# A graph-attention and linear-layer kernel: slots without loops, and s1 spread over the partitions by DMA instead of by matmul

### What does this kernel compute?

```python
# x, adj: 4096x128, 4096x4096 (0/1); in2: 4096x128; a1, a2: 128x1
def gnn(input1, in2, adj, a1, a2):
    e = input1 @ a1 + (in2 @ a2).T
    e = jnp.where(e > 0, e, 0.2 * e)
    att = jnp.where(adj > 0, e, NEG)
    att = jax.nn.softmax(att, axis=1)
    deg = jnp.sum(adj, axis=1, keepdims=True)
    att = 0.1 * (att * deg) + 0.9 * adj
    return att @ in2
x = x + gnn(_layernorm(x), in2, adj, a1, a2)
x = x + _layernorm(x) @ weight.T + bias
```

### Which lines change?

All slots are written out, with no hardware loop. From chunk 2 on, SyncE stores s1 (128 partitions x 2 values) to a row in DRAM, element by element, waits for it, and loads it repeated over the 128 partitions into `s1_bc`; the spread matmuls and ScalarE's copies of them go, except those of chunks 0 and 1. GpSimd works out the row sums before it issues the adjacency load of its slot, and the second layernorm's part ahead of both. ScalarE's copy of the turned tile no longer follows a copy of the spread, and in chunk 1 it comes before the second half of the sign tests. Left out of the diff are hunks in which only the test for an integer index or the loop's argument goes.

```diff
@@ -163,6 +163,7 @@
         s1_stored = [sem(f"s1_stored{b}") for b in range(2)]
         s1_spread = sem("s1_spread")
         s1_ready = sem("s1_ready")
+        s1_landed = [sem(f"s1_landed{b}") for b in range(2)]
         consts_ready = sem("consts_ready")
         ident_zeroed = sem("ident_zeroed")
 
...
@@ -228,31 +229,26 @@
         def cols(tile):
             return slice(tile * P, (tile + 1) * P)
 
-        def run_slots(eng, slot):
-
-            for c in range(BUFS):
-                slot(c, c)
-            with eng.Fori(1, CHUNKS // BUFS - 1) as quad:
-                for k in range(BUFS):
-                    slot(BUFS * quad + k, k)
-            for c in range(CHUNKS - BUFS, CHUNKS):
+        def run_slots(slot):
+
+            for c in range(CHUNKS):
                 slot(c, c % BUFS)
 
         def landed(n, b):
 
-            return 16 * (n // 2 + 1) if isinstance(n, int) else 8 * (n - b) + 16
+            return 16 * (n // 2 + 1)
 
         def adj_in(n, f):
 
-            return 16 * (n // BUFS + 1) if isinstance(n, int) else 4 * (n - f) + 16
+            return 16 * (n // BUFS + 1)
 
         def inner(c):
 
-            return not isinstance(c, int) or c >= 1
+            return c >= 1
 
         def ahead(c, k):
 
-            return not isinstance(c, int) or c + k < CHUNKS
+            return c + k < CHUNKS
 
         def wait_apart(eng, signal, value):
 
...
@@ -271,8 +267,18 @@
         @block.sync
         def _(sp):
             def store_s1(n, b):
-                sp.wait_ge(s1_ready, n + 1)
-                sp.dma_start(s1_rows[n:n + 1, :], s1_bc[b][0:1, :]).then_inc(s1_stored[b], 16)
+                if n < 2:
+                    sp.wait_ge(s1_ready, n + 1)
+                    sp.dma_start(s1_rows[n:n + 1, :], s1_bc[b][0:1, :]).then_inc(s1_stored[b], 16)
+                else:
+                    sp.wait_ge(pre_pool, PRE * n + 3)
+                    sp.dma_start(s1_rows[n].rearrange("(t p) -> p t", p=P), pre_s1[b][:, :],
+                                 allow_slow_non_contiguous=True).then_inc(s1_stored[b], 16)
+
+            def spread_s1(n, b):
+                sp.wait_ge(s1_stored[b], landed(n, b))
+                sp.wait_ge(steep_done, 4 * n - 4)
+                sp.dma_start(s1_bc[b][:, :], s1_rows[n].partition_broadcast(P)).then_inc(s1_landed[b], 16)
 
             sp.dma_start(a2_bc, a2.partition_broadcast(P)).then_inc(a2_landed, 16)
             sp.dma_start(in2_f[:, 0:QJ, :], in2[:, 0]).then_inc(in2_landed[0], 16)
...
@@ -303,6 +309,7 @@
                     sp.dma_start(out[c - 2], o_buf[b]).then_inc(out_stored[b], 16)
                 if c + 2 < CHUNKS:
                     store_s1(c + 2, b)
+                    spread_s1(c + 2, b)
             sp.wait_ge(out_ready, CHUNKS - 1)
             sp.dma_start(out[CHUNKS - 2], o_buf[CHUNKS % 2]).then_inc(out_stored[CHUNKS % 2], 16)
             last = (CHUNKS - 1) % 2
...
@@ -350,9 +357,9 @@
                                         ALU.pow).then_inc(pre_pool, 1)
                 pool.wait_ge(pre_pool, PRE * n + 2)
                 pool.wait_ge(pre_scaled, n + 1)
-                if not isinstance(n, int) or n >= 2:
+                if n >= 2:
                     pool.wait_ge(ac_ready, n - 1)
-                    pool.wait_ge(s1_spread, n - 1)
+                    pool.wait_ge(s1_stored[b], landed(n, b) - 16)
                 nc.gpsimd.tensor_tensor(pre_s1[b][:, :], pre_dot[b][:, :], pre_rstd[b][:, :],
                                         ALU.mult).then_inc(pre_pool, 1)
 
...
@@ -421,14 +428,15 @@
 
             for c in range(CHUNKS):
                 b = c % 2
+                if c >= 1:
+                    post(c - 1, 1 - b)
+                if c + 2 < CHUNKS:
+                    row_sums(c + 2, b)
                 if c + BUFS < CHUNKS:
                     pool.wait_ge(y_done, 2 * c + 2)
                     pool.wait_ge(minus_ready, 4 * c + 4)
                     load_adj(c + BUFS)
-                if c >= 1:
-                    post(c - 1, 1 - b)
                 if c + 2 < CHUNKS:
-                    row_sums(c + 2, b)
                     factors(c + 2, b, False)
             post(CHUNKS - 1, (CHUNKS - 1) % 2)
             with pool.If(range_left(pool) != 0):
...
@@ -469,10 +477,6 @@
             def copy_spread(n, b):
 
                 act.wait_ge(s1_spread, n + 1)
-                if not isinstance(n, int) or n >= 2:
-                    act.wait_ge(steep_done, 4 * n - 4)
-                    act.wait_ge(plus_ready, 4 * n - 4)
-                    act.wait_ge(s1_stored[b], landed(n, b) - 16)
                 nc.scalar.activation(s1_bc[b][:, :], spread_ps, ACT.Copy).then_inc(s1_ready, 1)
 
             def copy_turned(n):
...
@@ -526,15 +530,21 @@
                 b = f % 2
                 def prepare(q):
                     if ahead(c, 1):
-                        if q == 0:
-                            act.wait_ge(s1_ready, c + 2)
+                        if q == 0 and c == 0:
+                            act.wait_ge(s1_ready, 2)
+                        elif q == 0:
+                            act.wait_ge(s1_landed[1 - b], landed(c - 1, 1 - b))
                         sign_tests(c + 1, q, 1 - b)
 
 
-                order = [0, 1, "first", "second", 2, 3] if isinstance(c, int) and c < 2 else \
-                    [0, 1, "first", 2, 3, "second"]
+                order = [0, 1, "first", "second", 2, 3, "copies"] if c == 0 else \
+                    [0, 1, "first", "second", "copies", 2, 3] if c == 1 else \
+                    [0, 1, "first", 2, 3, "second", "copies"]
                 for step in order:
-                    if step == "first":
+                    if step == "copies":
+                        if inner(c):
+                            copy_turned(c - 1)
+                    elif step == "first":
                         numerator(c, 0, b)
                     elif step == "second":
                         numerator(c, 1, b)
...
@@ -542,12 +552,8 @@
                         prepare(step)
                     if step == 3 and ahead(c, 1):
                         exps(c + 1, 1 - b)
-                if ahead(c, 2):
-                    copy_spread(c + 2, b)
-                if inner(c):
-                    copy_turned(c - 1)
-
-            run_slots(act, slot)
+
+            run_slots(slot)
             copy_turned(CHUNKS - 1)
             with act.If(range_left(act) != 0):
                 with act.Fori(0, CHUNKS) as n:
...
@@ -570,10 +576,8 @@
             def spread(n, b):
 
                 pe.wait_ge(pre_pool, PRE * n + 3)
-                if not isinstance(n, int) or n >= 1:
+                if n >= 1:
                     pe.wait_ge(s1_ready, n)
-                if not isinstance(n, int) or n >= 4:
-                    pe.wait_ge(out_ready, n - 3)
                 for t in range(TILES):
                     ins = nc.tensor.matmul(spread_ps[:, cols(t)], pre_s1[b][:, t:t + 1].to_broadcast([P, P]),
                                            ident[:, :], start=True, stop=True)
...
@@ -581,10 +585,10 @@
 
             def linear(n):
                 pe.wait_ge(xnt_ready, n + 1)
-                pe.wait_ge(s1_ready, n + 4 if not isinstance(n, int) else min(n + 4, CHUNKS))
+                pe.wait_ge(s1_ready, 2)
                 if inner(n):
                     pe.wait_ge(out_ready, n)
-                if isinstance(n, int) and n == RANGE_AT:
+                if n == RANGE_AT:
                     pe.wait_ge(range_step, 5)
                     nc.tensor.matmul(outside_ps, range_col[:, 6:7], ones[:, 0:1],
                                      start=True, stop=True).then_inc(outside_summed, 1)
...
@@ -668,16 +672,13 @@
             masked_quarter(0, 3)
             y_quarter(2, 2)
             y_quarter(2, 3)
-            spread(2, 0)
-
             def slot(c, f):
                 b = f % 2
                 if not inner(c):
                     return
-                if isinstance(c, int) and c == 1:
+                if c == 1:
                     for q in range(QUARTERS):
                         masked_quarter(1, q)
-                    spread(3, 1)
                     pe.wait_ge(ffn_w_landed, 32)
                     turn(0)
                 else:
...
@@ -685,8 +686,6 @@
                         pe.wait_ge(tile_left, 2 * c + t - 1)
                         product(acc_u[t], plus[b], w_u, t, plus_ready, c).then_inc(u_done, 1)
                         if t == 1:
-                            if ahead(c, 2):
-                                spread(c + 2, b)
                             turn(c - 1)
                         product(acc_v[t], minus[b], w_v, t, minus_ready, c).then_inc(tile_done, 1)
                 if ahead(c, 2):
...
```

More of the change, by code:

```diff
@@ L448, in sign_tests @@
                 h = q % 2
-                if q >= 2 or not isinstance(n, int) or n >= 1:
+                if q >= 2 or n >= 1:
                     act.wait_ge(plus_ready, 4 * n + q - 1)
@@ L696, in slot @@
```

(16 more changed lines are left out.)

### What did one profiled run look like?

How to read it: one execution, slowest core, us unless ns; L and a number is a source line. 1 busy time by engine, 2 the same in 40 slices (tenths; PEclk the granted TensorE clock), 3 DMA queues, 4 the chain that set the end, 5 groups by cost and what they waited for, 6 DMA issues and landing times.

```text
span 403.7 us, 9169 instructions
## 1 busy us (share of the span) xinstructions
PE 368.8 (91%) x3237; PEld 319.9 (79%) x3237; DVE 311.4 (77%) x790; ACT 251.2 (62%) x638; POOL 152.0 (38%) x255
## 2 busy tenths in 40 slices
PE   0579999879999999999999599999999999999992
PEld 0368878678888888888888488888888888888881
DVE  3989788899796886959595764968869595968873
ACT  2499998787676492919376094764929293765100
POOL 1787051735353624243353503536341331500101
PEclk9999999999999999999999899999999999999997
DMA  6999996938565629091835608357290000000000
GB/s 208 253 213 215 219 180 117 202 69 182 110 141 108 140 60 190 29 190 48 154 82 119 134 15 164 71 103 145 55 196 26 15 15 2 13 3 15 13 2 29
DMA packets 17358, 42.84 MB, mean 106 GB/s; under 512 B 1936, under 2 KB 8608, under 8 KB 17312
## 3 DMA queue, kind: packets, MB, share of 16 engines
q0 software_dynamic: 9216, 33.56, 43.1%
q1 hardware_dynamic: 8096, 8.67, 6.8%
HBM read 73.66 MB, written 2.11 MB: 188 GB/s over the span
## 4 chain that ended last, share of the span: by engine, by line
PE 76%; ACT 11%; DVE 6%; issue 3%; DMA 2%; POOL 1%; SPq 0%; POOLq 0%; DVEq 0%; ACTq 0%
PE acc_u L598 25%; PE acc_v L598 25%; PE acc_y L598 22%; ACT steep L453 6%; ACT minus L506 2%; PE small L592 2%; DMA plus<-in 2%; PE small L578 1%; DVE plus L879 1%; DVE plus L756 1%; ACT weights_u L492 1%; PE turned L567 1%; ACT weights_v L498 1%; DVE minus L759 1%; POOL adj_all L339 0%
## 5 line engine op out<-in xcount | busy, mean ns | idle before, releaser
L453 ACT ACTIVATE steep<-s_bc,steep_s 128x256 bf16<-128x256 f32 x512 | 208.0, 496 | 11.5 <-DVE plus L756 11.4
L598 PE MATMUL acc_u<-weights_u,plus 128*128 128x258 f16 x1024 | 122.1, 275 | 5.6 <-issue 4.2
L598 PE MATMUL acc_y<-weights_y,adj_all 128*128 128x258 f16 x1024 | 121.1, 275 | 3.0 <-DVE lin L777 2.5
L598 PE MATMUL acc_v<-weights_v,minus 128*128 128x258 f16 x1024 | 120.3, 273 | 0.0
L598 PEld LDWEIGHTS acc_u<-weights_u,plus 128*128 128x128 bf16 x1024 | 100.3, 98 | 22.0 <-issue 4.8
L598 PEld LDWEIGHTS acc_y<-weights_y,adj_all 128*128 128x128 bf16 x1024 | 100.2, 98 | 18.7 <-DVE lin L777 2.8
L598 PEld LDWEIGHTS acc_v<-weights_v,minus 128*128 128x128 bf16 x1024 | 99.9, 98 | 14.4
L466 ACT ACTIVATE num<-acc_u,ac 128x129 f32<-128x129 f32 x32 | 11.5, 363 | 113.7 <-PE acc_u L598 113.7
L759 DVE TENSOR_TENSOR minus<-adj_all,plus 128x2048 bf16<-128x2048 bf16 x64 | 78.4, 1225 | 2.2
L756 DVE TENSOR_TENSOR plus<-adj_all,steep 128x2048 bf16<-128x2048 bf16 x64 | 78.5, 1226 | 0.9 <-ACT steep L453 0.9
L339 POOL DMA_DIRECT2D adj_all<-adj x64 | 36.0, 580 | 106.0 <-DVE minus L759 97.4
(11 more groups left out here) (78 smaller groups left out, 242.3 us busy)
## 6 DMA issues: line engine op xcount, KB each, us to landing
adj_all<-adj POOLq DMA_DIRECT2D x64, 512.0 KB, 8.9
plus<-in SPq DMA_DIRECT2D x4, 512.0 KB, 7.2
x_pre<-x SPq DMA_DIRECT2D x16, 128.0 KB, 2.1
x_res<-x SPq DMA_DIRECT2D x16, 128.0 KB, 2.2
out<-late SPq DMA_DIRECT2D x16, 128.0 KB, 5.2
s_rows<-s_bc SPq DMA_DIRECT2D x16, 1.0 KB
steep<-a SPq DMA_DIRECT2D x1, 64.0 KB, 3.1
a_bc<-a SPq DMA_DIRECT2D x1, 64.0 KB, 5.0
```

Source lines behind the costliest of these rows:

```text
L453: ins = nc.scalar.activation(steep[:, h, k, :], s1_bc[b][:, :], ACT.Relu, bias=steep_s2[:, jt:jt + 1], scale=STEEP)
L598: ins = nc.tensor.matmul(acc[:, 0:2 * WC], left[:, jt, cols(t)], right[:, jt, :, :].rearrange("p a b -> p (a b)"), start=(jt == 0), stop=( ...
```

### What were the times without the change?

| what | value |
|---|---|
| times of three runs | 406.33, 408.13 (median), 408.9 us |
| profiled execution: its own time, its span | 405.57 us, 403.7 us |
| busy share of TensorE, VectorE, ScalarE, GpSimd | 91%, 77%, 62%, 38% |
| mean granted TensorE clock | 0.989 of full speed |
| chain that ended last, by engine | TensorE 76%, ScalarE 11%, VectorE 6%, issue 3%, DMA 2% |
| issue to landing: 512 KB of adj, 128 KB of x, 128 KB of the output | 8.9, 2.1, 5.2 us |

### Did it help?

Run time went down by 2.6%.

The changed kernel takes 397.35 us (median of four runs, 395.88 to 398.74), the kernel before 408.02 us on the same chip: ratio 0.9743, 95% interval 0.9688 to 0.9798. It is faster by 10.7 us, inside the range given, 4.4 us above the point. The profiled execution took 398.74 us, its span 396.9 us, against 405.57 and 403.7. Every time and ratio in this document is of fast executions unless it says otherwise: one that takes over 1.5% more than the fastest of the same kernel is left out.

A forecast was written before the change was run, and what follows sets the result against it. TensorE was taken to set the time; gains of 1.6 + 5.3 + 2.6 + 5.8 = 15.3 us off 408.1 gave 392.8, so 393 us was predicted, between 388 and 400.

The forecast's parts named there:

- a late first landing: In chunk 3, s1 arriving late could take back some of the predicted gain; no size was given.
- TensorE bounds the kernel, so what leaves its order is time: TensorE's blocks run without a gap in a middle chunk; every wait removed is time, unless something new becomes late.
- The loop's jump back costs 5.8 us: Before acc_u of chunk 8: straight code removes the 4.18 us gap and the slower block (5.39 against 3.74 us).
- 1.6 us at chunk 1's spread and 2.6 us at the first linear step: Second removed spread: 0.55 us plus 1.02 us before it; first linear step: 2.60 us wait for ScalarE's tile copy goes.
- Twelve spreads, 5.3 us: On TensorE, the other twelve of 14 removed spreads save 0.45 us each, 5.3 us in all.
- Store plus load of s1 take 5 to 12 us: The way of s1 through DRAM, judged from an x load (2.1 us) and an output store (5.2 us).
- even with the adjacency load: The 5 to 12 us for s1's store plus load was to hold with the adjacency load issued beside them.
- 18 us of slack before VectorE notices: Row sums end at 204.32; ScalarE can start sign tests at 222.4, 18 us later, before VectorE's mask is late.
- The rival (a round trip of over 18 us, waits in every chunk, 419 us): Slow 256-element store behind the adjacency load; TensorE stalls 2 us in 13 chunks, about 419 us; slower: chance 0.05.

### Why the sum was too large: the stored elements took back 6.9 us

The main cause of the faster time: TensorE sets the time, and three stops left its order. Writing out the slots alone gave 6.3 us (406.97 to 400.66). The orders of GpSimd and ScalarE gave 5.0 us more (395.69 with s1 still spread by matmul). The third, the spread matmuls, is worth 5.2 us (390.46 with s1 stored in pairs of 8 bytes), but not in the kernel as changed: its stores of 256 single elements landed so late that 6.9 us were lost (397.35 against 390.46; 6.6 us by the ratios to the kernel before on each chip). So all of the 10.7 us that were measured come from the loops and the orders (11.3 us by themselves), and the way of s1 through DRAM, which the change is named for, gave nothing: the kernel without it measured 0.9706 of the kernel before (0.9671 to 0.9742), with it 0.9743 (0.9688 to 0.9798).

The prediction's gains were sound: it summed 15.3 us, and the three parts measured 6.3, 5.0 and 5.2. What it lacked was the loss. It said that a late first landing could take some back, and put no size to it in the sum; the measured time lies 4.4 us above its point for that reason (a loss of 6.6 to 6.9 us, gains 1.2 us larger than summed), and inside its range only because the range was wide enough for a cost that it had not worked out.

Point by point:

- **TensorE bounds the kernel, so what leaves its order is time.** Right. In a middle slot only the 0.45 us of the spread went, and chunk followed chunk as densely as before.
- **The loop's jump back costs 5.8 us.** Right: it was read as a gap of 4.18 us of "issue" and a block of 5.39 us behind it in place of 3.74. With only the loops gone, chunk 8 followed at once and the time fell by 6.3 us. That the gap belongs to the loop was argued from its place, and this run shows it, with the loops of ScalarE and VectorE taken out in the same edit; what TensorE's sequencer does in the gap no run shows. The Trainium skill (Runtime: NRT & Kernel Launch, Instruction fetch mechanics) says that a taken branch to a place that is not among the instructions already fetched has to wait for their fetch by DMA. The trace agrees in so far as the gap is one of issue, with no other engine to wait for, 4.18 us long.
- **1.6 us at chunk 1's spread and 2.6 us at the first linear step.** The size was about right: with the spreads kept, the orders alone were worth 5.0 us, and TensorE began chunk 2 at 82.49 us in place of 86.94. How the 5.0 us divide between GpSimd's order and ScalarE's no run shows. In the kernel as changed the 2.6 us did not go, however: 1.92 us of wait stayed, for another reason, the late landing.
- **Twelve spreads, 5.3 us.** Right as a price: from 395.69 us with s1 spread by matmul to 390.46 with s1 stored in pairs is 5.2 us.
- **Store plus load of s1 take 5 to 12 us.** This step failed. They took 18.4 and 21.3 us until the first sign test in the first two chunks that go through DRAM, and 17.9 us in a middle one. The estimate came from transfers of 128 KB (2.1 and 5.2 us to landing) as if fewer bytes could only be quicker. The store has 1 KB but 256 pieces of 4 bytes, and with no other traffic but one packet it took 8.4 us; as 128 pieces of 8 bytes it took 3.5 us beside the adjacency load and 2.8 us without it. The load of s1 was set too low as well: 9.2 us for the first and 8.1 us in the median beside the adjacency load, against 4.4 us where that load was held back; so the round trip still took 12.8 and 12.1 us with the pairs. And "even with the adjacency load" did not hold for the second store, which took 16.6 us. The Trainium skill (DMA: Bandwidth & Descriptors, Rules for kernel authors) says that a transfer whose last dimension is not contiguous becomes one descriptor per element and should be rearranged; the trace agrees: 272 packets for the 256 elements, 144 for the 128 pairs.
- **18 us of slack before VectorE notices.** The size was about right for a middle slot (row sums at 205.86 us, sign tests at 223.98, no wait on TensorE), but it was read in a middle slot alone, and the wrong consumer was watched. The first victim is ScalarE's copy of the turned tile, which TensorE's linear step needs and which in ScalarE's order stands behind two quarters of sign tests (6.5 us) in the first of these slots and behind all four (13 us) in the second. The linear step waited 1.92 us and 3.43 us (from start to start 5.7 us), the slower blocks behind (4.95 and 4.86 us against 3.74, granted clock 0.72 to 0.80 of full speed) cost another 2.3 us, and the longer linear steps 1.1 us. That is 9.1 us, less 0.7 us for two spreads saved: the 8.4 us by which TensorE began chunk 3 later than in the kernel with matmul spreads.
- **The rival (a round trip of over 18 us, waits in every chunk, 419 us).** The round trip was that long at the start (18.4 and 21.3 us); the waits came in two chunks in the profiled execution. With chunks 2 and 3 spread by matmul the one execution that was traced, of 405.29 us, waited 2.08 us in a later linear step and 10.88 us in another, behind a store of 25.8 us; so the later chunks are not safe from a long store, and how often one comes no run shows.
- **The adjacency load beside the store.** A rival cause tried and refuted as the main one: with the load held back until s1 had landed, the first store, with nothing beside it, still took 8.4 us, and the time was 399.31 us; with the load issued 7 to 11 us before most of the stores these took 9.8 us and more, and the time was 401.93 and 403.1 us. It is a second cause all the same: the second store took 16.6 us with the load issued beside it.

### What carries over to other kernels?

Count the pieces of a transfer, not its bytes: one KB in 256 pieces was slower than 128 KB in long rows, and one change of layout, with the reader taking the stride, was worth 6.9 us. When an engine off the critical path becomes late, follow its whole order to whatever the critical engine takes from it, not only the product that the change touches, and do it in the first slots too: slack that was read in a middle slot was not there at the start. A change of several parts deserves one run per part: here the one that it is named for was the one that gave nothing.

### What did the runs show of the hardware?

- The store of 128 x 2 floats to a DRAM row element by element took 8.0 to 8.4 us alone, 8.7 to 16.6 us beside an adjacency load, in one execution of 405.29 us once 25.8 and once 18.8 us; as 128 pairs of 8 bytes 2.8 us alone and 3.1 to 4.8 us beside the load. The step from pairs to elements is more than double for double the pieces; only these two forms were run. The trace shows the packets of a store alone within 0.4 us, some 1 us after its issue, and the landing 7 us later for elements, 1.6 us later for pairs; what passes in between it does not show.
- Its neighbours were slow too: an adjacency load landed after 16.3 us in place of 8.9, 12.7 us with the store as pairs, and after 9.2 us where it was issued only once s1 had landed. While the first store of elements was under way all DMA traffic ran at 21 GB/s, against 211 GB/s in the same stretch of the kernel before; it was 21 GB/s beside the store as pairs too, which was over after 3.5 us in place of 9.2.
- A jump back of the hardware loop left TensorE idle for 4.18 us. Behind it the granted clock was 0.59 over the 4 us from 228 us, so mostly at the lower level (1.2 of 2.4 GHz).
- With 448 of ScalarE's 512 sign tests reading their 256 floats with a stride of two elements, the mean was 512 ns in place of 495.
